# Where the FP4 rounding of h runs: two ScalarE passes and unit-matrix matmuls in place of two VectorE passes, and new hand-written orders on every engine

## The chip, the cores and the metric

One core of a Trainium2 chip runs the whole program. The metric is the device time of one execution in microseconds (us). The engines are TensorE (PE; its weight loads are PEld), VectorE (DVE), ScalarE (ACT), GpSimd (POOL) and SyncE (SP, which here only issues DMAs). Each executes its own list of instructions in the order written, and engines wait for one another through semaphores.

## The reference

x is 4 x 1024 x 128. It is layer-normalised; the result goes through a per-channel complex recurrence and through a gated feed-forward block whose operands are quantised to FP4 in blocks of 16.

```python
xn = _layernorm(x)                       # over the last 128
filt = phazor[None, :] ** t * phazor_init[None, :]
conv = ifft(fft(filt, 2L) * fft(xn, 2L))[:L]             # a long convolution per channel
attn = ((conv + last_conv * phazor ** t * phazor) * gate).real

def fp4_quant_dequant(v):                # blocks of 16 along the last axis
    scale = max(max(abs(v_block)) / 6, 1e-12)
    return GRID[searchsorted(MID, abs(v / scale))] * sign(v) * scale

g = einsum('bsk,nk->bsn', q(xn), q(w_gate))              # 128 -> 352
u = einsum('bsk,nk->bsn', q(xn), q(w_up))                # 128 -> 352
h = silu(g) * u
out = x + attn + einsum('bsk,nk->bsn', q(h), q(w_down))  # 352 -> 128
```

## The kernel before

The 4096 rows of x are 32 tiles of 128 rows. Four tiles are a group (8 groups, two per sequence); two tiles are a pair (16 pairs). The weights are quantised and transposed first; then a loop over the pairs q does all the rest.

**Per group.** ScalarE normalises x (`normalise`, L592) with the mean and inverse deviation that VectorE made. x is quantised by VectorE (block maxima, L967), GpSimd (divide, two subtractions, scale: L383, L388, L393, L398) and ScalarE (square and add a constant: L599, L604). TensorE turns the normalised and the quantised x (L750, L758), ScalarE copies both out of PSUM. For the recurrence GpSimd multiplies by a table (L421), VectorE scans (L1030), GpSimd multiplies by a second table (L436).

**Per pair.** TensorE makes gate and up (L774, L783) from f32 operands, `up` into one of two PSUM slots of two banks each (`in_slot(q)`). ScalarE takes the silu of the gate (L624). Then VectorE works on the slot of 128 x 704 elements: product (L981), block maxima (L985), scales and reciprocals (L996, L999), division (L1004). ScalarE writes `big = abs(K * h)` as bf16 (L634), VectorE rounds by `max(big, FLOOR) - h` twice (L1009 back into the slot, L1016 into `hn`), and GpSimd multiplies `hn` by the scales into `hq` (L449). TensorE turns `hq` (L809), ScalarE copies it (L630), TensorE adds x (a matmul with the unit matrix, L819), the two parts of the recurrence (L820, L822) and the down product (L830) in the bank `ps_o`, and ScalarE copies a group of four tiles out (L638) for the DMA.

**Order.** Every engine's list is written out by the loop over q: on VectorE the rounding of pair q-1, then product to division of pair q, then one scan. The next `up` into a slot waits for L1016 of the pair that held it (`s_hn`).

**Statistics.** Mean and variance come from `moments` (L911); `statistics` turns them into `rstd` and `shift` in 17 small VectorE operations in a chain, once for groups 0 and 1 (tiles of 8 columns), once for groups 2 to 7 (24 columns, L918 to L937), the second time between the division of pair 0 and the rounding of pair 0. All its operands are in SBUF.

Of the kernel before, what the change touches and what calls it, by code (L numbers as in the profile page):

```python
# [7 lines left out]
def build(nc, x_in, params_in, w_in, out):  # L8
    F32, BF16, I32 = mybir.dt.float32, mybir.dt.bfloat16, mybir.dt.int32
    ALU = mybir.AluOpType  # L10
# [4 lines left out]
    P = 128  # L15
# [21 lines left out]


    TINY = 1e-12
    NUDGE = 1.0 + 2.0 ** -22  # L40


    K = 2.0 ** 22
    FLOOR = 1.5 * K

# [3 lines left out]


# [5 lines left out]
    with ctx:  # L56
# [13 lines left out]
        w_big = sb("w_big", [P, GU], BF16)  # L70
        w_amax = sb("w_amax", [P, WB])
        w_scale = sb("w_scale", [P, WB])
# [3 lines left out]
        wd_T = sb("wd_T", [P, NCH, D])  # L76
        ident = sb("ident", [P, P])
        consts = sb("consts", [P, 4])

# [17 lines left out]
        mean = sb("mean", [P, NT])  # L97
        var = sb("var", [P, NT])
        rstd = sb("rstd", [P, NT])
        tmp = sb("tmp", [P, NT])  # L100
        shift = sb("shift", [P, NT])

        xn = [sb(f"xn{k}", [P, GT]) for k in range(3)]
        xv = [sb(f"xv{k}", [P, GT]) for k in range(3)]
        xsq = sb("xsq", [P, GT])
        xbig = [sb(f"xbig{k}", [P, GT]) for k in range(2)]
        xt = [sb(f"xt{k}", [P, GT]) for k in range(2)]
        xn_T = [sb(f"xn_T{k}", [P, GT]) for k in range(2)]
# [995 lines left out]
```

## Time and profile before

| | us |
|---|---|
| median of 2 runs | 146.94 (145.99 to 147.89) |
| the profiled execution, its own time | 146.05 |
| its span, first to last instruction | 144.2 |
| busy: PE / DVE / ACT / POOL | 113.6 / 129.1 / 93.4 / 110.8 |

The profile is of one execution. Times in its rows are us from the start of the span, single durations in the grouped rows are ns. Idle time of an engine in a grouped row stands behind the second bar, with the engine that ended it. Matmul ends are modelled, and matmuls overlap, so start-to-start distances tell more of TensorE than busy time. PEclk in the rows by stretch is the granted TensorE clock as a share of full speed.

### The profile page before, as it was taken

The page shows a single profiled execution, that of the slowest core. Times are in us where ns is not written, and L with a number is a line of the kernel's source. Part 1 is how long each engine was busy: PE and PEld are TensorE (multiplying, and loading weights), DVE is VectorE, ACT ScalarE, POOL GpSimd, SP SyncE. Part 2 cuts the span into 40 slices and gives each one's busy share as a digit, 9 for nine tenths or more (in the row PEclk, how much of TensorE's full clock was granted, in tenths as well). Part 3 has the DMA queues.
Part 4 walks back from the last instruction along what each step waited for, and adds up shares of the span by engine and source line. Part 5 has one row for each costly group of instructions (what it writes and reads, how often), then busy time and mean ns, then how long its engine had stood idle before and what let it go on. Part 6 is the DMA issues. An engine that isn't in the chain of part 4 may idle for free. (4 is left out here: it accounts for less than half of the span.)

```text
span 144.2 us, 2120 instructions
## 1 busy us (share of the span) xinstructions
PE 113.6 (79%) x641; PEld 84.8 (59%) x641; DVE 129.1 (90%) x222; ACT 93.4 (65%) x199; POOL 110.8 (77%) x127
## 2 busy tenths in 40 slices
PE   4506899630958499989989998999899899998783
PEld 4403355310534578586758776786767587787672
DVE  0899999999999995999999999999999999999950
ACT  3979747845595549828983984698378426662532
POOL 3678994991559988997999799889979995848220
PEclk9999999997589999999999999999999999999999
DMA  5970000000000000100010010001000100100202
GB/s 152 282 303 5 0 2 0 2 0 0 2 0 0 0 5 0 73 0 5 0 73 0 0 73 7 2 0 73 0 0 5 73 0 0 73 0 0 77 0 73
DMA packets 2890, 4.90 MB, mean 34 GB/s; under 512 B 448, under 2 KB 832, under 8 KB 2880
## 3 DMA queue, kind: packets, MB, share of 16 engines
q1 hardware_dynamic: 2736, 4.77, 9.4%
q8 instruction: 5, 0.08, 0.2%
q14 instruction: 5, 0.04, 0.1%
q10 hardware_dynamic: 144, 0.00, 0.1%
HBM read 2.67 MB, written 2.10 MB: 33 GB/s over the span
## 5 line engine op out<-in xcount | busy, mean ns | idle before, releaser
L774 PE MATMUL ps_g<-wg_T,xq_T 128*128 128x352 f32 x64 | 27.8, 518 | 9.4 <-ACT silu L624 9.4
L624 ACT ACTIVATE silu<-ps_g 128x352 f32<-128x352 f32 x32 | 14.7, 460 | 17.9 <-PE ps_g L774 17.9
L830 PE MATMUL ps_o<-wd_T,hq_T 128*128 128x128 f32 x174 | 24.2, 275 | 0.0
L449 POOL TENSOR_TENSOR hq<-hn,den 128x704 f32<-128x704 bf16 x15 | 20.8, 1389 | 3.7 <-DVE hn L1016 3.7
L783 PE MATMUL ps_u<-wu_T,xq_T 128*128 128x352 f32 x64 | 23.3, 486 | 0.0
L830 PEld LDWEIGHTS ps_o<-wd_T,hq_T 128*128 128x128 f32 x174 | 22.1, 194 | 0.0
L634 ACT ACTIVATE big<-ps_u 128x704 bf16<-128x704 f32 (+1 forms) x17 | 12.3, 725 | 12.8 <-DVE ps_u L1004 12.7
L774 PEld LDWEIGHTS ps_g<-wg_T,xq_T 128*128 128x128 f32 x64 | 10.4, 202 | 14.8 <-ACT silu L624 13.4
L809 PEld LDWEIGHTS ps_h<-ident,hq 128*128 128x128 f32 x96 | 12.2, 142 | 10.3 <-issue 4.6
L630 ACT COPY hq_T<-ps_h 128x384 f32<-128x384 f32 x32 | 15.1, 473 | 4.4 <-PE ps_h L809 4.4
L809 PE MATMUL ps_h<-ident,hq 128*128 128x128 f32 x96 | 16.0, 275 | 2.2 <-POOL hq L449 1.0
L388 POOL TENSOR_TENSOR xt<-xbig,xv 128x512 f32<-128x512 f32 (+1 forms) x9 | 10.4, 1155 | 8.6 <-ACT xbig L604 8.6
L592 ACT ACTIVATE xn<-x_all,shift,rstd 128x128 f32<-128x128 f32 x32 | 13.7, 489 | 4.4 <-DVE shift L937 4.4
L819 PE MATMUL ps_o<-x_all,ident 128*128 128x128 f32 x58 | 11.6, 282 | 5.1 <-issue 3.2
L1009 DVE SCALAR_TENSOR_TENSOR ps_u<-big,ps_u 128x704 f32<-128x704 bf16 (+1 forms) x17 | 14.1, 834 | 1.6 <-ACT big L634 1.5
L1004 DVE TENSOR_TENSOR ps_u<-ps_u,inv 128x704 f32<-128x704 f32 (+1 forms) x17 | 14.4, 855 | 0.6
L985 DVE TENSOR_REDUCE ps_u<-ps_u 128x44 f32<-128x704 f32 x16 | 14.4, 899 | 0.5
L819 PEld LDWEIGHTS ps_o<-x_all,ident 128*128 128x128 f32 x58 | 9.3, 191 | 9.4 <-issue 7.9
L783 PEld LDWEIGHTS ps_u<-wu_T,xq_T 128*128 128x128 f32 x64 | 11.9, 203 | 4.8 <-issue 1.2
L1016 DVE SCALAR_TENSOR_TENSOR hn<-big,ps_u 128x704 bf16<-128x704 bf16 (+1 forms) x17 | 14.3, 843 | 0.5
L981 DVE TENSOR_TENSOR ps_u<-silu,ps_u 128x704 f32<-128x704 f32 x16 | 14.2, 890 | 0.2 <-PE ps_u L783 0.2
L436 POOL TENSOR_TENSOR y_re<-g_re,out_re 128x512 f32<-128x512 f32 x8 | 10.2, 1274 | 2.4 <-DVE g_re L1030 2.4
(157 smaller groups left out, 259.4 us busy)
## 6 DMA issues: line engine op xcount, KB each, us to landing
x_all<-x_in SPq DMA_DIRECT2D x8, 256.0 KB, 6.9
out<-x_all SPq DMA_DIRECT2D x7, 256.0 KB, 2.0
w_raw<-w_in SPq DMA_DIRECT2D x1, 560.0 KB, 6.5
out<-x_all SPq DMA_DIRECT2D x1, 128.0 KB, 1.7
out<-x_all SPq DMA_DIRECT2D x2, 64.0 KB, 1.5
par<-params_in ACTq DMA_DIRECT2D x1, 3.5 KB, 3.0
```

The costliest lines, as they stand in the source:

```text
L449: pool.tensor_tensor(hq_blocks(q), hn_blocks(q), pair_scales(den[q % 4]), ALU.mult).then_inc(s_hq, 1)
L624: act.activation(silu[q % 2][:, j, :], ps_g[:, 0:I], ACT.Silu).then_inc(s_silu, 1)
L630: act.copy(hq_T[t % 3][:, :], ps_h[:, 0:NCH * P]).then_inc(s_hTc, 1)
L774: pe.matmul(ps_g[:, 0:I], x_cols(t), wg_T[:, :], start=True, stop=True).then_inc(s_gate, 1)
L783: pe.matmul(slot(q)[:, j, 0:I], x_cols(t), wu_T[:, :], start=True, stop=True).then_inc(s_up, 1)
L809: m = pe.transpose(ps_h[:, c * P:(c + 1) * P], hq[q % 3][:, j, CUT[c]:CUT[c] + P], ident[:, :])
L819: pe.matmul(o, ident[:, :], x_all[:, t, :], start=True, stop=False)
L830: m = pe.matmul(o, hq_T[t % 3][:, c * P:(c + 1) * P], wd_T[:, c, :], start=False, stop=(c == NCH - 1))
L981: dve.tensor_tensor(in_slot(q), silu[q % 2][:, :, :], in_slot(q), ALU.mult).then_inc(s_h, 1)
L985: dve.tensor_reduce(maxima(q)[:, 0:HBP].rearrange("p (j b) -> p j b", b=HB), slot_blocks(q), X_AXIS, ALU.max, apply_absolute_value=True).t ...
L1004: dve.tensor_tensor(slot_blocks(q, j0, j1), slot_blocks(q, j0, j1), pair_scales(inv[q % 2], j0, j1), ALU.mult).then_inc(s_hv, 1)
L1016: dve.scalar_tensor_tensor(hn[q % 3][:, j0:j1, :], big[q % 2][:, j0:j1, :], FLOOR, in_slot(q, j0, j1), ALU.max, ALU.subtract).then_inc(s_h ...
```

## The change

**h.** ScalarE makes two passes in place of one: `square_h` reads the slot and writes bf16, `big_h` adds a constant in bf16. TensorE then adds `+big` and `-big` to the slot by matmuls with a bf16 unit matrix and its negative, which rounds the f32 sum in PSUM. VectorE's two rounding passes are gone; instead it multiplies the slot by the scales into `hq` (`scale_h`), which GpSimd did. The next `up` into a slot now waits for `scale_h` (`s_hq`).

**Weights.** Gate and up weights are rounded in the same way, each on its own bank, and arrive by three DMAs instead of one.

**x into the output.** ScalarE copies a group of x into the output bank ahead of the sums (`open_out`, right behind `copy_out` of the group before), and TensorE leaves out its unit-matrix matmul, except for the last three tiles.

**Statistics.** The same chain is written as single steps, with its temporaries in a free corner of PSUM (`temp`); the steps stand between other VectorE work. For group 0, x is centred on GpSimd (`centre`) and its quantisation starts before `rstd` is known.

**Buffers and orders.** More buffers for most tiles (first lines of the diff), and each engine's list is now written out call by call. The last pair is handled as two halves from product to scale.

The diff, cut to its core:

```diff
@@ buffers @@
+    STAT = ((0, 2), (2, 8))
+    STAT_SLOT = (0, 1)
+    NXV, NXB, NXQ, NU, NST, NY = 4, 3, 4, 3, 3, 4
+    ND, NS, NB, NH, NHT = 4, 3, 3, 4, 10
...
@@ GpSimd @@
-            def scale_h(q):
-                pool.tensor_tensor(hq_blocks(q), hn_blocks(q), pair_scales(den[q % 4]),
-                                   ALU.mult).then_inc(s_hq, 1)
...
@@ ScalarE @@
-            def big_h(q, n, j0, j1):
-                act.wait_ge(s_hv, done(q, n))
-                act.activation(big[q % 2][:, j0:j1, :], in_slot(q, j0, j1), ACT.Abs, scale=K).then_inc(s_big, 1)
...
+            def square_h(n):
+                q, j0, j1 = UNITS[n]
...
+                act.activation(sqh[n % 2][:, j0:j1, :], in_slot(q, j0, j1), ACT.Square,
+                               scale=math.sqrt(BEND)).then_inc(s_hsq, 1)
+            def big_h(n):
+                q, j0, j1 = UNITS[n]
...
+                act.activation(big[n % NB][:, j0:j1, :], sqh[n % 2][:, j0:j1, :], ACT.Identity,
+                               bias=base_c).then_inc(s_big, 1)
+            def open_out(g):
+                act.wait_ge(s_x[g], 16)
...
+                    act.wait_ge(s_oc, g)
+                n = TG if g < NG - 1 else 1
+                act.copy(ps_o[:, 0:n * D], flat(x_all[:, g * TG:g * TG + n, :])).then_inc(s_open, 1)
...
@@ TensorE @@
-            def sum_parts(t, o):
...
-                pe.matmul(o, ident[:, :], x_all[:, t, :], start=True, stop=False)
...
+            def round_weight(n):
...
+                pe.matmul(weight_bank(n), unit[0][:, :], w_big[n][:, :], start=False, stop=False, skip_group_check=True)
+                pe.matmul(weight_bank(n), unit[1][:, :], w_big[n][:, :], start=False, stop=True,
+                          skip_group_check=True).then_inc(s_wr, 1)
...
+            def round_h(n):
+                q, j0, j1 = UNITS[n]
+                pe.wait_ge(s_big, n + 1)
+                for k in range(2):
+                    for j in range(j0, j1):
+                        m = pe.matmul(slot(q)[:, j, 0:I], unit[k][:, :], big[n % NB][:, j, :],
+                                      start=False, stop=(k == 1), skip_group_check=True)
+                m.then_inc(s_hr, 1)
...
+            def sum_parts(t):
...
+                pe.wait_ge(s_yre, g + 1)
+                pe.wait_ge(s_yim, g + 1)
+                if t <= NT - TG:
+                    pe.wait_ge(s_open, g + 1)
...
+                pe.matmul(out_cols(t), in_tiles(y_re[g % NY])[:, j, :], ident[:, :], start=False, stop=False,
+                          is_transpose=True, skip_group_check=True)
+                pe.matmul(out_cols(t), in_tiles(y_im[g % NY])[:, j, :], ident[:, :], start=False, stop=True,
+                          is_transpose=True, skip_group_check=True).then_inc(s_sum, 1)
...
@@ VectorE, statistics @@
-            def statistics(g0, g1, n):
...
-                dve.tensor_tensor(tmp[:, ts], bn[:, ts, 1], bn[:, ts, 4], ALU.subtract).then_inc(s_ln, 1)
-                dve.tensor_tensor(var[:, ts], bn[:, ts, 2], bn[:, ts, 5], ALU.add).then_inc(s_ln, 1)
-                dve.tensor_tensor(mean[:, ts], bn[:, ts, 1], bn[:, ts, 4], ALU.add).then_inc(s_ln, 1)
...
-                ln_step(dve.tensor_tensor(var[:, ts], tmp[:, ts], var[:, ts], ALU.add))
...
+        def temp(n, k):
+            w = (STAT[n][1] - STAT[n][0]) * TG
+            return slot(STAT_SLOT[n])[:, 1, 384 + k * w:384 + (k + 1) * w]
...
+            def stat_sum(n):
...
+                dve.tensor_tensor(temp(n, 0), bn[:, ts, 1], bn[:, ts, 4], ALU.add).then_inc(s_stat[n], 1)
...
+            def stat_diff(n):
...
+                dve.tensor_tensor(temp(n, 1), bn[:, ts, 1], bn[:, ts, 4], ALU.subtract).then_inc(s_stat[n], 1)
...
+            def stat_diff2(n):
...
+                dve.tensor_tensor(gap[:, ts], bn[:, ts, 1], bn[:, ts, 4], ALU.subtract).then_inc(s_stat[n], 1)
...
+            def stat_m2(n):
...
+                dve.scalar_tensor_tensor(temp(n, 2), bn[:, ts, 2], D * 1e-5, bn[:, ts, 5], ALU.add,
+                                         ALU.add).then_inc(s_stat[n], 1)
...
+            def stat_var(n):
...
+                dve.scalar_tensor_tensor(temp(n, 2), temp(n, 2), 1.0 / D, gap_sq[:, ts], ALU.mult,
+                                         ALU.add).then_inc(s_stat[n], 1)
...
@@ VectorE, weights and h @@
-            def round_w():
...
-                dve.scalar_tensor_tensor(w_v, w_big[:, :], FLOOR, w_v, ALU.max, ALU.subtract).then_inc(s_wstep, 1)
-                dve.wait_ge(s_wstep, 4)
-                dve.scalar_tensor_tensor(w_v, w_big[:, :], FLOOR, w_v, ALU.max, ALU.subtract).then_inc(s_wstep, 1)
...
-            def shift_h(q, n, j0, j1):
...
-                dve.scalar_tensor_tensor(in_slot(q, j0, j1), big[q % 2][:, j0:j1, :], FLOOR, in_slot(q, j0, j1),
-                                         ALU.max, ALU.subtract).then_inc(s_ht, 1)
...
-            def shift_back_h(q, n, j0, j1):
...
-                dve.scalar_tensor_tensor(hn[q % 3][:, j0:j1, :], big[q % 2][:, j0:j1, :], FLOOR, in_slot(q, j0, j1),
-                                         ALU.max, ALU.subtract).then_inc(s_hn, 1)
...
+            def scale_weight(n):
+                dve.wait_ge(s_wr, n + 1)
+                dve.tensor_tensor(blocks(w_q[:, W_COLS[n]]), blocks(weight_bank(n)),
+                                  spread(w_den[:, weight_blocks(n)]), ALU.mult).then_inc(s_wq, 1)
...
+            def scale_h(n):
+                q, j0, j1 = UNITS[n]
+                dve.wait_ge(s_hr, n + 1)
+                if q >= NH:
+                    dve.wait_ge(s_hT, PAIR * (q - NH + 1))
+                dve.tensor_tensor(hq_blocks(q, j0, j1), slot_blocks(q, j0, j1),
+                                  pair_scales(den[q % ND], j0, j1), ALU.mult).then_inc(s_hq, 1)
...
```

Three places show what moved. First VectorE behind the division of pair 0, where the second statistics begin; before (`tmp`, `var`, `rstd` are SBUF tiles of the statistics):

```order
L999 RECIPROCAL inv<-den 128x44
L1004 TENSOR_TENSOR ps_u<-ps_u,inv 128x2x352
L918 TENSOR_TENSOR tmp<-bn 128x24
L919 TENSOR_TENSOR var<-bn 128x24
L920 TENSOR_TENSOR mean<-bn 128x24
L922 SCALAR_TENSOR_TENSOR tmp<-tmp 128x24
L925 TENSOR_SCALAR var<-var 128x24
L928 TENSOR_TENSOR var<-tmp,var 128x24
L929 TENSOR_SCALAR rstd<-var 128x24
L932 TENSOR_TENSOR tmp<-rstd 128x24
L933 SCALAR_TENSOR_TENSOR tmp<-tmp,var 128x24
L935 SCALAR_TENSOR_TENSOR rstd<-tmp,rstd 128x24
```

Now, with `ps_u` as target of the temporaries:

```order
L1545 TENSOR_TENSOR ps_u<-silu,ps_u 128x2x352
L1414 TENSOR_TENSOR ps_u<-bn 128x24
L1418 TENSOR_TENSOR ps_u<-bn 128x24
L1422 TENSOR_TENSOR gap<-bn 128x24
L1426 SCALAR_TENSOR_TENSOR ps_u<-bn 128x24
L1551 TENSOR_REDUCE ps_u<-ps_u 128x44
L1432 SCALAR_TENSOR_TENSOR gap_sq<-ps_u,gap 128x24
L1438 SCALAR_TENSOR_TENSOR ps_u<-ps_u,gap_sq 128x24
L1568 TENSOR_SCALAR den<-ps_u 128x44
L1444 TENSOR_SCALAR rstd<-ps_u 128x24
L1596 COPY ps_u<-vec 128x1
L1455 TENSOR_TENSOR ps_u<-ps_u,rstd 128x24
```

The chain no longer stands in one piece behind the division (L1004): it begins behind the product of pair 0 (L1545), between the passes on h, and ends ahead of the product of pair 1.

Second, VectorE in the loop, from one division to the next; before:

```order
L1004 TENSOR_TENSOR ps_u<-ps_u,inv0 128x2x352
L1030 SCALAR_TENSOR_TENSOR g_re1<-ps_u,turned,u_re1 128x512
L1009 SCALAR_TENSOR_TENSOR ps_u<-big0,ps_u 128x2x352
L1016 SCALAR_TENSOR_TENSOR hn2<-big0,ps_u 128x704
L981 TENSOR_TENSOR ps_u<-silu1,ps_u 128x2x352
L985 TENSOR_REDUCE ps_u<-ps_u 128x44
L996 TENSOR_SCALAR den3<-ps_u 128x44
L999 RECIPROCAL inv1<-den3 128x44
L1004 TENSOR_TENSOR ps_u<-ps_u,inv1 128x2x352
```

Now, from one product to the next (L1590 is `scale_h`, of the pair before):

```order
L1545 TENSOR_TENSOR ps_u<-silu2,ps_u 128x2x352
L1551 TENSOR_REDUCE ps_u<-ps_u 128x44
L1590 TENSOR_TENSOR hq0<-ps_u,den0 128x704
L1568 TENSOR_SCALAR den1<-ps_u 128x44
L1609 SCALAR_TENSOR_TENSOR g_re1<-ps_u,turned,u_re1 128x512
L1577 RECIPROCAL inv1<-den1 128x44
L1582 TENSOR_TENSOR ps_u<-ps_u,inv1 128x2x352
L1545 TENSOR_TENSOR ps_u<-silu0,ps_u 128x2x352
```

The two passes L1009 and L1016 on `big` are gone, and one pass `hq<-ps_u,den` (L1590) stands behind the maxima of the next pair.

Third, ScalarE from the rounding operand of one pair to that of the next; before (`big`, L634):

```order
L634 ACTIVATE big1<-ps_u 128x704
L638 COPY x_all<-ps_o 128x512
L624 ACTIVATE silu1<-ps_g 128x352
L630 COPY hq_T0<-ps_h 128x384
L624 ACTIVATE silu1<-ps_g 128x352
L630 COPY hq_T1<-ps_h 128x384
L617 COPY xq_T1<-ps_x 128x512
L592 ACTIVATE xn1<-x_all,shift,rstd 128x128 x2
L634 ACTIVATE big0<-ps_u 128x704
```

Now (`sqh` is `square_h`, L786; `big` from `sqh` is `big_h`, L794; `ps_o<-x_all` is `open_out`, L804):

```order
L786 ACTIVATE sqh0<-ps_u 128x704
L773 ACTIVATE silu2<-ps_g 128x352
L794 ACTIVATE big0<-sqh0,consts 128x704
L779 COPY hq_T9<-ps_h 128x384
L809 COPY x_all<-ps_o 128x512
L692 ACTIVATE turned<-g_im2,vec 128x1
L804 COPY ps_o<-x_all 128x512
L699 ACTIVATE turned<-g_re2,turned,cos_t 128x1
L759 COPY xn_T0<-ps_x 128x4x128
L779 COPY hq_T0<-ps_h 128x384
L786 ACTIVATE sqh1<-ps_u 128x704
L794 ACTIVATE big1<-sqh1,consts 128x704
```

One instruction per pair became two, each waiting for the one ahead, and `open_out` stands behind the copy of the output bank with one small operation between.

## Rows read from the trace of the kernel before

**Rows 1.** The page, busy us, share of the span and instructions of each engine.

```profile
PE 113.6 (79%) x641; PEld 84.8 (59%) x641; DVE 129.1 (90%) x222; ACT 93.4 (65%) x199; POOL 110.8 (77%) x127
```

**Rows 2.** Busy time by stretch between starts of product rows, columns as headed.

```profile
core 0: us, PE busy (x) PEld busy (x) DVE busy (x) ACT busy (x) POOL busy (x), PEclk, DMA share, GB/s
...
22.33:35.49 13.16, 6.54 (x26) 3.59 (x26) 12.57 (x24) 8.32 (x17) 8.86 (x8) 0.94 0.00 1
...
43.94:99.43 55.49, 49.25 (x307) 38.21 (x305) 52.26 (x69) 39.59 (x85) 51.02 (x44) 1.00 0.05 20
99.43:132.82 33.39, 30.65 (x201) 24.62 (x200) 32.48 (x43) 19.25 (x41) 27.40 (x22) 1.00 0.05 17
132.82:144.20 11.38, 7.48 (x58) 6.47 (x56) 5.98 (x12) 4.25 (x11) 2.17 (x2) 1.00 0.14 48
```

**Rows 3.** Timeline (start, us, engine, line, operation) from the first product to the second.

```profile
22.33 0.90 DVE L981 TENSOR_TENSOR ps_u<-silu,ps_u 128x704 f32<-128x704 f32 x1 [0.22 <-PE ps_u L783]
...
27.53 1.17 DVE L928 TENSOR_TENSOR var<-tmp,var 128x24 f32<-128x24 f32 x1
...
28.61 1.27 POOL L421 TENSOR_TENSOR u_im<-xn_T,in_im 128x512 f32<-128x512 f32 x1
28.73 1.19 DVE L929 TENSOR_SCALAR rstd<-var 128x24 int32<-128x24 int32 x1
...
33.67 0.18 DVE L937 SCALAR_TENSOR_TENSOR shift<-mean,rstd 128x24 f32<-128x24 f32 x1
...
35.49 0.89 DVE L981 TENSOR_TENSOR ps_u<-silu,ps_u 128x704 f32<-128x704 f32 x1
```

**Rows 4.** VectorE groups by form: busy us, mean ns, idle before.

```profile
L985 DVE TENSOR_REDUCE ps_u<-ps_u 128x44 f32<-128x704 f32 x16 | 14.4, 899 | 0.5
...
L1004 DVE TENSOR_TENSOR ps_u<-ps_u,inv 128x704 f32<-128x704 f32 x15 | 13.5, 899 | 0.5
L1016 DVE SCALAR_TENSOR_TENSOR hn<-big,ps_u 128x704 bf16<-128x704 bf16 x15 | 13.3, 887 | 0.5
L1009 DVE SCALAR_TENSOR_TENSOR ps_u<-big,ps_u 128x704 f32<-128x704 bf16 x15 | 13.1, 875 | 1.5 <-ACT big L634 1.5
...
L999 DVE RECIPROCAL inv<-den 128x44 f32<-128x44 f32 x11 | 4.7, 428 | 0.4
...
L996 DVE TENSOR_SCALAR den<-ps_u 128x44 f32<-128x44 f32 x11 | 2.2, 197 | 0.3
...
L1004 DVE TENSOR_TENSOR ps_u<-ps_u,inv 128x352 f32<-128x352 f32 x2 | 1.0, 528 | 0.0
...
L962 DVE TENSOR_TENSOR w_q<-ps_u,w_scale 128x768 f32<-128x768 f32 x1 | 1.0, 956 | 0.0
```

**Rows 5.** ScalarE groups by form, same columns.

```profile
L634 ACT ACTIVATE big<-ps_u 128x704 bf16<-128x704 f32 x15 | 11.4, 760 | 12.3 <-DVE ps_u L1004 12.2
...
L604 ACT ACTIVATE xbig<-xsq,consts 128x512 f32<-128x512 f32 x7 | 5.1, 722 | 0.2
...
L638 ACT COPY x_all<-ps_o 128x512 f32<-128x512 f32 x7 | 4.1, 586 | 2.6 <-PE ps_o L830 2.4
...
L604 ACT ACTIVATE xbig<-xsq,consts 128x256 f32<-128x256 f32 x2 | 1.0, 508 | 0.1
```

**Rows 6.** Timeline of TensorE in the loop, start and us.

```profile
80.42 1.35 PE L783 MATMUL ps_u<-wu_T,xq_T 128*128 128x352 f32 x4
81.61 0.38 PE L819 MATMUL ps_o<-x_all,ident 128*128 128x128 f32 x2
81.83 0.28 PE L820 MATMUL ps_o<-ident,y_re 128*128 128x128 f32 x1
```

**Rows 7.** The page, costliest groups: GpSimd's scaling of h.

```profile
L449 POOL TENSOR_TENSOR hq<-hn,den 128x704 f32<-128x704 bf16 x15 | 20.8, 1389 | 3.7 <-DVE hn L1016 3.7
```

**Rows 8.** Timeline at the end: VectorE's last instruction and the last copy out.

```profile
138.29 0.78 DVE L1068 TENSOR_TENSOR hq<-hn,den 128x352 f32<-128x352 bf16 x1
...
142.01 0.27 ACT L720 COPY x_all<-ps_g 128x128 f32<-128x128 f32 x1 [0.57 <-PE ps_g L830]
```

More of the change, by code:

```diff
@@ new lines, in _ @@
+            divide_h(0)
+            stat_newton(1, 1, 0)
+            stat_newton(1, 1, 1)
+            stat_newton(1, 1, 2)
+            stat_newton(1, 2, 0)
+            stat_newton(1, 2, 1)
+            stat_newton(1, 2, 2)
+            stat_shift(1)
+            product(1)
+            decay_column(1)
+            maxima_h(1)
+            maxima_x(2)
+            scale_h(0)
+            scales(1)
+            scales_x(2)
+            inverses(1)
+            inverses_x(2)
+            divide_h(1)
@@ new lines, in _ @@
+            maxima_x(3)
+            product(2)
+            maxima_h(2)
+            scales(2)
+            inverses(2)
+            scale_h(1)
+            divide_h(2)
+            scan_im(0, 3)
+            scan_re(0, 3)
+            product(3)
+            maxima_h(3)
+            scales(3)
+            scale_h(2)
+            inverses(3)
+            divide_h(3)
+            maxima_x(4)
+            product(4)
+            maxima_h(4)
+            scales(4)
+            inverses(4)
+            scale_h(3)
@@ new lines, in _ @@
+            divide_h(4)
+            scan_im(1, 5)
+            product(5)
+            maxima_h(5)
+            scale_h(4)
+            scales(5)
+            scan_re(1, 5)
+            inverses(5)
+            divide_h(5)
+            product(6)
+            maxima_x(5)
+            maxima_h(6)
+            scales(6)
+            inverses(6)
+            scale_h(5)
+            scan_re(2, 6)
+            divide_h(6)
+            product(7)
+            scan_im(2, 7)
+            maxima_h(7)
+            scales(7)
@@ new lines, in _ @@
+            scale_h(6)
+            inverses(7)
+            divide_h(7)
+            maxima_x(6)
+            product(8)
+            maxima_h(8)
+            scales(8)
+            scale_h(7)
+            inverses(8)
+            scan_re(3, 8)
+            scan_im(3, 8)
+            divide_h(8)
+            product(9)
+            scan_re(4, 9)
+            maxima_h(9)
+            scale_h(8)
+            scales(9)
+            inverses(9)
+            divide_h(9)
+            product(10)
+            scan_im(4, 10)
@@ new lines, in _ @@
+            maxima_x(7)
+            maxima_h(10)
+            scales(10)
+            scale_h(9)
+            inverses(10)
+            divide_h(10)
+            product(11)
+            maxima_h(11)
+            scales(11)
+            scale_h(10)
+            scan_re(5, 11)
+            inverses(11)
+            divide_h(11)
+            scan_im(5, 12)
+            product(12)
+            maxima_h(12)
+            scale_h(11)
+            scales(12)
+            inverses(12)
+            divide_h(12)
@@ new lines, in _ @@
+            product(13)
+            maxima_h(13)
+            scale_h(12)
+            scales(13)
+            inverses(13)
+            scan_re(6, 13)
+            scan_im(6, 13)
+            divide_h(13)
+            product(14)
+            scan_re(7, 14)
+            maxima_h(14)
+            scales(14)
+            scale_h(13)
+            scan_im(7, 14)
+            inverses(14)
+            product(15)
+            divide_h(14)
+            maxima_h(15)
+            scales(15)
+            product(16)
```

1806 lines of the change are left out of this document (1201 added, 605 removed).

## The prediction

> **What bounds the kernel now.** I read first the busy shares of the engines: VectorE is busy for 129.1 of 144.2 us, no other engine above 113.6 [rows 1]. Then the busy time by stretch, cut at the starts of products, since each pair begins with one [rows 2]. There are four parts. The front, to the first product, takes 22.33 us [rows 3]. From the first product to the second it takes 13.16. Fourteen steps of a pair lead from there, 35.49, to the last product at 132.82: 97.33 us, 6.95 each. The tail takes 11.38. In the stretch 43.94 to 99.43, eight pairs, VectorE is busy 52.26 of 55.49 us, and in the next, five pairs, 32.48 of 33.39: it is the bound there. The others are not far: per pair of the first of these stretches (divide by 8) VectorE has 6.53 us, GpSimd 6.38, TensorE 6.16, ScalarE 4.95; in the second (by 5) 6.50, 5.48, 6.13 and 3.85. So the question is less what VectorE loses than what the other engines then allow.
>
> The third view is the timeline between the first two products [rows 3]. The chain of pair 0 (3.3 us, worked out below) ends near 25.7; the last step of the statistics starts at 33.67. Seventeen operations on 24 columns fill this: the last takes 0.18 us, but two others 1.17 and 1.19. The second of them ran from 28.73 to 29.92 beside a GpSimd operation from 28.61 to 29.88: it ended 0.04 us after that one. These long ones are waits for GpSimd, not work, although VectorE counts as busy for 12.57 of the 13.16 us [rows 2].
>
> **The loop, per pair.** VectorE loses two passes, 0.875 and 0.887 us, and gains `scale_h`. That one has no row; the nearest are the division (PSUM in, broadcast scales from SBUF, 0.899) and the scaling of the weights from PSUM into SBUF (0.956 for 768 columns, 0.88 for 704) [rows 4]. I take 0.89; 0.88 and 0.90 are the ends. So VectorE goes from 6.53 to 5.66, in the second stretch from 6.50 to 5.63.
>
> GpSimd loses 1.39 [rows 7]: 6.38 becomes 4.99, and it is no bound any more.
>
> ScalarE gains a second pass on h and half a copy of the output bank. The first pass on h keeps its form (PSUM to bf16, 0.760). The second has no row: the same operation with the same constant takes 0.722 for 512 columns and 0.508 for 256 in f32 [rows 5], 0.84 ns per column, so 0.88 for 704; between 0.72, if 704 cost no more than 512, and 0.99, in proportion. `open_out` is the mirror of the copy out, 0.586 per group, 0.29 per pair. ScalarE goes from 4.95 to 6.12, and from 3.85 to 5.02.
>
> TensorE loses the unit-matrix product of x. Two tiles cost 2 x 0.22 us by the starts at 81.61 and 81.83 [rows 6], so 0.44 goes. It gains four bf16 matmuls of 352 columns. An f32 one is two instructions each; four of these start in the 1.19 us from 80.42 to 81.61, 0.30 each [rows 6]. A bf16 one is one instruction, so four cost between 0 and 1.19; I take the middle, 0.60. The Trainium skill ("TensorE: Matmul & The Clock Gate", section "Back-to-back issue gap") gives N / 2.4 + 2.5 ns per matmul at full clock, which as an estimate is 0.60 for the four; the sum by it would be the same, and no row here shows it. Busy time of TensorE becomes 6.16 - 0.44 + 0.60 = 6.32, but as matmul ends are modelled, part of that is the tail behind each stream, and a denser engine has fewer tails.
>
> So three engines stand at 5.7 to 6.3 per pair where one stood at 6.5. The step can't be below ScalarE's 6.12 where x is still handled, and with in-order lists of three nearly equal engines some waiting is left. I take 6.4, just above the largest busy sum, for all 14 steps: 89.6 us instead of 97.3. The ends are 6.0 (ScalarE's sum for nine steps, VectorE's for five, every wait hidden: 5.95) and 7.0 (0.6 us of waiting per step).
>
> At this place a rule speaks against the change. What the rows show first: over the same 704 columns ScalarE's pass takes 0.760 us, VectorE's 0.875 and 0.887 [rows 4, 5]. The Trainium skill ("ScalarE: Activation LUTs", section "Rules for kernel authors") says that max, add and mul belong on VectorE, which it calls up to three times as fast in bf16 with one source. By that rule the passes moved would gain nothing and the step stay at 6.95, the time at 142.8. These passes have two sources and touch PSUM, and for them the rows say the opposite.
>
> **Between the first two products.** The pair's own chain is product 0.90, maxima 0.90, scales 0.20, reciprocal 0.43, division 0.90: 3.3 [rows 3, 4]. The 17 operations at 0.18 to 0.20 add 3.2, gaps and two small copies 0.3. Their temporaries are now in PSUM, so what could wait for GpSimd is less. With no wait it is 6.8; with all waits kept 13.2. I take one wait of 1.2, like the rows at 27.53 and 28.73: 8.0. The Trainium skill ("SBUF — State Buffer", section "Who interferes with whom") says that a VectorE instruction with two SBUF inputs contends with GpSimd, and with at most one does not, outside certain modes; the rows agree, as the two long ones have all their operands in SBUF. By the rule four of the 17 (both inputs from `bn`) can still wait, up to 4.8 us, and the time would be 3.6 later than mine.
>
> **Front and tail.** In the front VectorE loses the two rounding passes on the weights, but the first product waits for the chain division, ScalarE, rounding, scaling, transposes, copies, gate, silu, which has as many links as before. I leave 22.3, with 21 and 24 as ends.
>
> The tail, from the product of the first half of the last pair. On VectorE two half products, two half maxima and two half divisions at 0.53 [rows 4] are 3.2; two scales and reciprocals at 0.2 and 0.3, estimated for 22 columns from the rows for 44, are 1.0; the whole division and scaling of pair 14 are 1.8: 6.0. Behind the last division come the half square 0.46 and half constant 0.59 (slopes of [rows 5]), rounding and hand-overs 0.6 and the half scaling 0.53: 2.2. From the end of the last scaling (139.07) to the start of the last copy it was 2.94 [rows 8]; the work there is the same, 2.9. The copy takes 0.27, and from its end, 142.28, to the end of the span it was 1.92. In all 13.3, against 11.4: the halves are serial, and the trip through ScalarE and TensorE is longer than two VectorE passes. The ends are 12 and 14.5.
>
> **Sum.** 22.3 + 8.0 + 89.6 + 13.3 = 133.2 us of span. The profiled execution took 146.05, 1.85 more than its span, so **135.1 us**. The median of the runs shown is 146.94, 0.9 above that execution. A measurement of this kernel can tell some 2% from no change: below 144.0 is faster, above 149.9 slower.
>
> **Rivals.** (1) *Waits are hidden entirely.* The lists overlap several pairs and the buffers are deeper, which speaks for it; three engines at 90 to 100% speak against. With 5.95 per step, 83.3, the time is 128.8. Chance 0.13.
>
> (2) *The trip of h is exposed.* VectorE's `scale_h` stands in its list behind other work of the next pair; if ScalarE, filled to 6.1, reaches `square_h` late, VectorE waits there, everything behind it too, and ScalarE then waits for the division. At 0.6 to 1.2 us of waiting per step beyond 6.4 the time is 143.5 to 152. For it: ScalarE has silu, copies, x and h in one list, so every late piece delays the rest. Against: between a division and its scaling stand a product, maxima and mostly a scan, 2 to 3 us. Chance 0.12, three quarters of it within 2%.
>
> (3) *Slower.* The same place, but as a ring: two passes, four matmuls and their hand-overs are 0.76 + 0.88 + 0.60 + 0.2 = 2.4 us, and if nothing covers them a step is 5.66 + 2.4 = 8.1, 113.4 for 14, and the time 158.9. It decides for slower from a step of 7.46, that is when 1.8 of the 2.4 are exposed at every pair. The lists as written cover more, so chance 0.05.
>
> (4) *The statistics keep their waits*, so that part of the change does nothing: 13.2 in place of 8.0, the time 140.3. This lies in my range; I count it with the forecast.
>
> **Numbers.** The forecast, 130.5 to 140.5, has 0.70. Range 128.5 to 143.5: low end rival 1, high end a step of 7.0. Faster 0.83 (forecast and rival 1), same 0.09 (most of rival 2), slower 0.08 (rival 3 and the rest).
>
> **What would show it.** Right: first product near 22, second near 30, later products 6.2 to 6.6 apart, ScalarE and TensorE busy above 90% in the loop, GpSimd near 75%. In the waits of VectorE, `scale_h` waiting for TensorE should sum to under 8 us. The forecast is wrong if the four matmuls take well over 0.6 a pair, if the second product comes after 34, or if ScalarE's two passes take over 1.8 together.

## The result and the profile after

The change takes 130.64 us (median, 130.29 to 131.19) against 145.98 (145.28 to 148.22) for the kernel before in the same comparison: a ratio of 0.897, 95% interval 0.895 to 0.900. The forecast was 135.1, the range 128.5 to 143.5. The profiled execution of the change took 129.34 us, its span 127.5. The executions fall into groups by their mean granted clock (six took 130.64 to 131.19 at 0.947, five 130.29 to 130.56 at 0.987, the profiled one, the shortest, is at 0.960), so differences under 2 us are read by stretch below.

The page of the changed kernel, busy us of each engine, answers to [rows 1]:

```profile
PE 111.1 (87%) x657; PEld 83.9 (66%) x657; DVE 107.9 (85%) x217; ACT 108.6 (85%) x226; POOL 90.8 (71%) x117
```

VectorE lost 21 us, GpSimd 20; ScalarE gained 15. TensorE went down by 2.5, although it was given more work than was taken from it.

The same kernel by stretch, cut at the starts of products as in [rows 2] (front, first to second product, second to third, eight steps, five steps, tail):

```profile
core 0: us, PE busy (x) PEld busy (x) DVE busy (x) ACT busy (x) POOL busy (x), PEclk, DMA share, GB/s
0.00:22.60 22.60, 13.36 (x52) 8.53 (x53) 16.69 (x72) 17.13 (x39) 18.76 (x51) 0.85 0.34 119
22.60:29.07 6.47, 3.58 (x13) 1.71 (x11) 6.20 (x24) 5.31 (x10) 5.52 (x10) 1.00 0.01 3
29.07:35.36 6.29, 5.83 (x21) 3.28 (x21) 5.58 (x13) 5.83 (x14) 1.84 (x5) 0.73 0.00 0
35.36:82.36 47.00, 45.96 (x281) 35.29 (x282) 44.76 (x60) 46.46 (x98) 41.21 (x36) 1.00 0.05 18
82.36:113.14 30.78, 30.63 (x200) 24.28 (x199) 28.07 (x37) 25.93 (x52) 22.35 (x20) 1.00 0.07 26
113.14:127.50 14.36, 11.73 (x97) 10.77 (x96) 6.65 (x16) 7.97 (x18) 1.12 (x1) 1.00 0.12 39
```

Against before, stretch for stretch: first to second product 13.16 to 6.47 (-6.7), second to third 8.45 to 6.29 (-2.2), eight steps 55.49 to 47.00 (-8.5), five steps 33.39 to 30.78 (-2.6), tail 11.38 to 14.36 (+3.0), front +0.3; in sum -16.7. In the eight steps (5.88 each) ScalarE is busy 99% of the time, TensorE 98%, VectorE 95%. In the five (6.16 each) TensorE stands at 99.5%.

The groups of the parts that were priced, answering to [rows 4, 5]: line, engine, operation, shapes, count, busy us, mean ns, idle before.

```profile
L1590 DVE TENSOR_TENSOR hq<-ps_u,den 128x704 f32<-128x704 f32 x15 | 13.2, 878 | 0.5 <-PE ps_u L1147 0.4
...
L794 ACT ACTIVATE big<-sqh,consts 128x704 bf16<-128x704 bf16 x15 | 13.4, 894 | 0.3
...
L786 ACT ACTIVATE sqh<-ps_u 128x704 bf16<-128x704 f32 x15 | 11.5, 769 | 2.0 <-DVE ps_u L1582 1.8
...
L804 ACT COPY ps_o<-x_all 128x512 f32<-128x512 f32 x7 | 4.2, 600 | 0.6 <-ACT x_all L809 0.4
```

TensorE's timeline in the loop (start, us), with the four bf16 products of one pair and the products behind them:

```profile
60.67 0.76 PE L1147 MATMUL ps_u<-big,unit 128*128 128x352 bf16 x4
61.26 0.83 PE L1191 MATMUL ps_o<-wd_T,hq_T 128*128 128x128 f32 x6
```

From start to start 0.59 us. And the waits of VectorE from 35.36 to 113.14 us (tile, releaser, us in total, times, longest):

```profile
DVE ps_u L1545 <- PE ps_u L1140: 2.6, 4, 1.3
DVE g_im L1623 <- issue: 0.7, 2, 0.4
DVE ps_u L1529 <- PE ps_u L1140: 0.5, 2, 0.3
DVE hq L1590 <- PE ps_u L1147: 0.4, 1, 0.4
```

In 78 us VectorE waits 4.2. `scale_h`, behind the trip of h through ScalarE and TensorE, waits 0.4 of that.

### The profile page after: what moved, and what is told of

Read it like the earlier page. It is cut to its first block, busy times and chain, and to the rows that moved or that the text cites. A ratio compares the mean times of both kernels' runs of the same rounds, so it can differ in the third digit from the quotient of the medians.

```text
span 127.5 us, 2333 instructions
## 1 busy us (share of the span) xinstructions
PE 111.1 (87%) x657; PEld 83.9 (66%) x657; DVE 107.9 (85%) x217; ACT 108.6 (85%) x226; POOL 90.8 (71%) x117
## 4 chain that ended last, share of the span: by engine, by line
PE 64%; ACT 14%; DVE 7%; issue 5%; POOL 5%; DMA 2%; ACTq 0%; POOLq 0%
PE ps_o L1191 15%; PE ps_g L1125 11%; PE ps_u L1140 10%; PE ps_h L1159 7%; PE ps_u L1147 5%; ACT xn L734 3%; POOL xc L428 3%; PE ps_o L1179 3%; PE ps_o L1181 2%; DMA par<-params_in 2%; PE ps_x L1099 2%; PE ps_x L1110 2%; ACT sqh L786 2%; PE ps_o L1063 1%; PE ps_o L1064 1%
## 5 line engine op out<-in xcount | busy, mean ns | idle before, releaser
L1125 PE MATMUL ps_g<-wg_T,xq_T 128*128 128x352 f32 x64 | 25.6, 483 | 0.6 <-ACT xq_T L766 0.5
L1590 DVE TENSOR_TENSOR hq<-ps_u,den 128x704 f32<-128x704 f32 (+1 forms) x17 | 14.2, 837 | 3.0 <-PE ps_u L1147 2.8
L1545 DVE TENSOR_TENSOR ps_u<-silu,ps_u 128x704 f32<-128x704 f32 (+1 forms) x17 | 14.3, 843 | 2.7 <-PE ps_u L1140 2.6
L503 POOL TENSOR_TENSOR u_im<-xn_T,in_im 128x512 f32<-128x512 f32 x8 | 10.2, 1274 | 7.1 <-ACT xn_T L759 7.1
L794 ACT ACTIVATE big<-sqh,consts 128x704 bf16<-128x704 bf16 (+1 forms) x17 | 14.6, 858 | 0.4
L1551 DVE TENSOR_REDUCE ps_u<-ps_u 128x44 f32<-128x704 f32 (+1 forms) x17 | 14.4, 847 | 0.3
L786 ACT ACTIVATE sqh<-ps_u 128x704 bf16<-128x704 f32 (+1 forms) x17 | 12.5, 733 | 2.0 <-DVE ps_u L1582 1.8
L1147 PE MATMUL ps_u<-big,unit 128*128 128x352 bf16 x64 | 13.0, 325 | 0.7 <-ACT big L794 0.7
L1125 PEld LDWEIGHTS ps_g<-wg_T,xq_T 128*128 128x128 f32 x64 | 10.2, 195 | 4.3 <-issue 2.2
L511 POOL TENSOR_TENSOR y_re<-g_re,out_re 128x512 f32<-128x512 f32 x8 | 10.2, 1275 | 2.1 <-DVE g_re L1609 2.1
L451 POOL TENSOR_TENSOR xt<-xbig,xv 128x512 f32<-128x512 bf16 (+1 forms) x9 | 9.5, 1060 | 2.5 <-ACT xbig L751 2.4
L519 POOL TENSOR_TENSOR y_im<-g_im,out_im 128x512 f32<-128x512 f32 x8 | 10.2, 1273 | 1.1 <-DVE g_im L1623 1.0
```

Of the source, the lines that this page charges most:

```text
L786: act.activation(sqh[n % 2][:, j0:j1, :], in_slot(q, j0, j1), ACT.Square, scale=math.sqrt(BEND)).then_inc(s_hsq, 1)
L794: act.activation(big[n % NB][:, j0:j1, :], sqh[n % 2][:, j0:j1, :], ACT.Identity, bias=base_c).then_inc(s_big, 1)
L1125: pe.matmul(ps_g[:, 0:I], x_cols(t), wg_T[:, :], start=True, stop=True).then_inc(s_gate, 1)
L1147: m = pe.matmul(slot(q)[:, j, 0:I], unit[k][:, :], big[n % NB][:, j, :], start=False, stop=(k == 1), skip_group_check=True)
L1551: dve.tensor_reduce(maxima(q, j0)[:, j0 * HB:j1 * HB].rearrange("p (j b) -> p j b", b=HB), slot_blocks(q, j0, j1), X_AXIS, ALU.max, apply_ ...
```

## The experiments

The theory after the result: the loop became shorter because VectorE and GpSimd gave work to TensorE and ScalarE, and now three engines (ScalarE, TensorE, VectorE) stand within 0.3 us per step in the eight steps; the statistics became shorter because their operands left SBUF. Rivals: new orders and buffers did it, or one engine alone binds now. A step is the distance from one product to the next. The edits are shown shortened: `..` stands for arguments, and one line for a call that stands at every pair. All stretches below are from the profiled execution of each kernel, us:

| kernel | span | first to second product | second to third | eight steps | five steps | tail |
|---|---|---|---|---|---|---|
| before | 144.2 | 13.16 | 8.45 | 55.49 | 33.39 | 11.38 |
| changed | 127.5 | 6.47 | 6.29 | 47.00 | 30.78 | 14.36 |
| old rounding in the changed kernel | 140.8 | 6.32 | 7.29 | 53.66 | 34.79 | 15.84 |
| no rounding of h | 126.0 | 6.31 | 7.01 | 46.40 | 29.52 | 13.84 |
| no unit matrix products of h | 127.9 | 6.33 | 8.45 | 46.46 | 29.92 | 14.09 |
| no second ScalarE pass | 128.6 | 6.47 | 8.20 | 46.48 | 30.57 | 14.25 |
| x opened by TensorE | 134.0 | 6.47 | 8.16 | 48.98 | 32.66 | 15.21 |
| second maxima on VectorE | 136.5 | 7.12 | 7.04 | 52.05 | 32.93 | 14.46 |
| statistics in SBUF | 131.7 | 8.69 | 7.96 | 46.93 | 30.78 | 14.37 |
| before, statistics in PSUM | 141.0 | 10.20 | 8.45 | 55.36 | 33.40 | 11.46 |
| y added on GpSimd | 129.0 | 6.32 | 8.45 | 46.60 | 31.17 | 13.61 |
| TensorE kept busy | 127.0 | 6.48 | 5.63 | 47.09 | 30.79 | 14.33 |
| kept busy, y added | 126.0 | 6.40 | 5.63 | 47.09 | 30.52 | 13.64 |

The column "second to third" varies from 5.63 to 8.45 for a reason of its own (the clock, below). Small effects are therefore read from the other columns.

**Old rounding in the new frame.** Was it the moved work or the new orders?

```diff
-    act.activation(sqh[..], in_slot(q, j0, j1), ACT.Square, ...)
-    act.activation(big[..], sqh[..], ACT.Identity, bias=base_c)
+    act.activation(big[..], in_slot(q, j0, j1), ACT.Abs, scale=K)
-    round_h(n)                                   # TensorE
-    dve.tensor_tensor(hq.., slot.., den.., ALU.mult)
+    dve.scalar_tensor_tensor(slot.., big.., FLOOR, slot.., ALU.max, ALU.subtract)
+    dve.scalar_tensor_tensor(hn.., big.., FLOOR, slot.., ALU.max, ALU.subtract)
+    pool.tensor_tensor(hq.., hn.., den.., ALU.mult)
```

> The changed kernel with the rounding of h as before: one ScalarE pass, two VectorE passes, GpSimd scales; the last pair's halves scaled on VectorE. Buffers, statistics, and orders of everything else stay those of the change. Theory (the loop gained because VectorE lost 0.87 us and GpSimd 1.39 per pair): the step from the second to the last product goes from 6.0 back to 6.6 to 7.0, with VectorE and GpSimd both above 90% busy there, and the time is 138 to 143. Rival (the new orders and deeper buffers gained it): the step stays under 6.3, the time under 134.

144.17 us (ratio to before 0.988, 0.983 to 0.994); the step 6.84. The theory's time was 138 to 143, so it came out worse still, and the tail is the longest of all at 15.84. Its windows of the two long stretches:

```profile
36.51:90.17 53.66, 44.43 (x249) 32.23 (x250) 51.67 (x68) 42.55 (x92) 50.95 (x44) 1.00 0.04 16
90.17:124.96 34.79, 29.46 (x180) 22.45 (x178) 32.30 (x43) 21.29 (x44) 30.18 (x26) 1.00 0.06 23
```

VectorE (third) is busy 96 and 93%, GpSimd (fifth) 95 and 87%; over 90% was expected of both throughout. With these orders and buffers but the old division of work, nothing of the loop's 11 us is gained (88.45 against 88.88 for the thirteen steps). The orders of the change were written for its own division of work, so this says that they do not gain alone, not that they are needless. Nor does it part VectorE from GpSimd: both get their work back here, and before the change GpSimd was busy 51.02 us of the eight steps, VectorE 52.26 [rows 2].

**Work taken away.**

```diff
-    round_h(n)                                   # no unit matrix products: scale_h waits for big_h
```

> The changed kernel without the four unit matrix products per pair (the rounding itself is left out; ScalarE's two passes stay and scale_h waits for them): TensorE loses 0.60 us per pair. Theory (TensorE binds in the last five steps, ScalarE beside it in the eight before): 82 to 113 us shrinks by 1.5 to 2.5 us, the eight steps before by under 1, the tail by about 1; time 126.5 to 128.5 against 130.6. Rival (TensorE binds everywhere): 14 x 0.6 = 8.4 less, 122. Rival (ScalarE binds everywhere): within 1 us of 130.6.

129.64 us (ratio 0.888, 0.884 to 0.891). That is above the theory's 126.5 to 128.5, and by the time alone it fits the rival in which ScalarE binds everywhere; the next run speaks against that one. The eight steps lose 0.5, the tail 0.3, the five 0.9 where 1.5 to 2.5 was expected: in all 1.7 of the 8.4 that TensorE no longer does.

```diff
-    big_h(n)                                     # the unit matrix products take sqh
```

> The changed kernel without ScalarE's second pass on h (the unit matrix products take the squares, so that nothing is rounded): ScalarE loses 0.89 us per pair. Theory (TensorE stands 0.1 us behind ScalarE in the middle of the loop and binds at its end): the eight steps from 35 to 82 us shrink by 0 to 1.5 us, the last five by nothing, the tail by 0.5; time 128.5 to 130.3. Rival (ScalarE binds): 5 to 8 us less, below 126.

128.63 us (ratio 0.880, 0.874 to 0.885). That ratio rests on three runs of 128.44 to 128.63 at a mean granted clock of 0.960, where the change took 129.34; two more took 130.44 and 130.66 at 0.947, where the change took 130.64 to 131.19. At the same clock the gain is thus 0.6 to 0.8 between medians. By stretch (the trace is of a run at 0.947): 0.5, 0.2 and 0.1 less. ScalarE's busy time fell by 11 us and bought under 1, as the theory had it.

```diff
-    square_h(n); big_h(n); round_h(n)            # scale_h waits for divide_h
```

> The changed kernel with the rounding of h left out whole (no square, no constant, no unit matrix products; scale_h follows the division): ScalarE loses 1.66 and TensorE 0.60 us per pair, VectorE nothing. Theory (three engines stand within 0.5 us of each other): VectorE, 5.6 us per pair, now binds, the step is 5.6 to 5.8 instead of 6.0, VectorE above 96% busy, the time 124 to 127.5. Rival (ScalarE and TensorE alone bind and VectorE has room): the step falls by more than 0.5 us, the time under 122.

128.37 us (ratio 0.882, 0.877 to 0.887): 0.9 above the upper end of the theory's 124 to 127.5, and far from the rival's 122. The step is 5.92 over all 14, above the theory's 5.6 to 5.8; it is 5.80 in the eight and 5.90 in the five. The two windows:

```profile
36.24:82.64 46.40, 42.77 (x249) 32.19 (x250) 44.58 (x61) 36.45 (x83) 40.43 (x36) 1.00 0.05 18
82.64:112.16 29.52, 28.13 (x179) 22.48 (x179) 27.82 (x38) 18.19 (x41) 22.38 (x20) 1.00 0.07 27
```

In the eight steps VectorE is 96% busy, TensorE 92%, the others under 90%. All three runs with work taken away end at 46.40 to 46.48 us there, whichever engine was relieved, and in each VectorE is busy 44.6 to 44.7. That points to VectorE's list as the next limit, 0.08 us per step behind the present one.

**Work added.** If three engines stand together, added work shows at once, on whichever it lies.

```diff
-    act.copy(ps_o[:, 0:n * D], x_all[..])        # open_out
+    pe.matmul(ps_o[:, 0:n * D], ident, x_all[..], start=True, stop=True)
```

> The changed kernel with one part undone: TensorE, not ScalarE, puts x into the output bank, with one unit matrix product of 512 columns per group. TensorE gains 0.43 us per pair, ScalarE loses 0.29. Theory (TensorE binds or is 0.1 us from it): 4 to 6 us slower, 134.5 to 136.5. Rival (ScalarE binds): 1 to 3 us faster, 128 to 129.5.

135.53 us (ratio 0.928, 0.923 to 0.933), 4.9 more, as the theory had it. The five steps, at 6.53, hold no free time on TensorE (second number of the row below):

```profile
86.13:118.79 32.66, 32.66 (x207) 25.85 (x206) 28.12 (x37) 24.56 (x48) 22.36 (x20) 1.00 0.07 25
```

```diff
+    dve.tensor_reduce(spare.., slot_blocks(q, j0, j1), X_AXIS, ALU.max, ...)
```

> The changed kernel with one VectorE pass more per pair: the block maxima of h are taken twice, once into a spare tile, 0.90 us. Theory (VectorE is busy 5.6 of 5.9 us and stands beside the other two): the step rises by 0.5 to 0.8 us, VectorE above 97% busy, the time 138 to 142. Rival (VectorE has room): the step rises by under 0.3 us, the time stays under 135.

139.13 us (ratio 0.956, 0.948 to 0.964); the step 6.57, 0.57 more for 0.90 of work. In the eight steps (52.05) VectorE is busy 50.76, 97.5%. So VectorE's distance to the limit is about 0.3 us per step, and it binds from there on. The rival of room on VectorE falls. The row of the eight steps:

```profile
37.06:89.11 52.05, 48.49 (x281) 35.13 (x282) 50.76 (x68) 47.68 (x99) 41.28 (x37) 1.00 0.05 16
```

**The statistics.**

```diff
-            return slot(STAT_SLOT[n])[:, 1, 384 + k * w:384 + (k + 1) * w]
+            return stat_tmp[n][:, k * w:(k + 1) * w]          # in SBUF
```

> The changed kernel with one thing undone: the statistics' temporaries lie in SBUF again, in the same steps and the same order. Theory (the waits for GpSimd vanished because most operands now are in PSUM): single steps of the second batch take 0.8 to 1.2 us again where GpSimd works beside them, the second product starts at 31 to 36 instead of 29.1, and the time is 133 to 137 against 130.6. Rival (the waits vanished because the steps now stand between other work, and because GpSimd has other work at that time): the second product stays within 0.5 us of 29.1 and the time within 0.7 us of 130.6.

133.58 us (ratio 0.916, 0.910 to 0.921); the second product at 31.66. VectorE's timeline there (start, us), and the GpSimd operations beside the three steps:

```profile
25.86 1.05 DVE L1439 SCALAR_TENSOR_TENSOR stat_tmp<-stat_tmp,gap_sq 128x24 f32<-128x24 f32 x1
...
27.16 1.02 DVE L1456 TENSOR_TENSOR stat_tmp<-stat_tmp,rstd 128x24 f32<-128x24 f32 x1
...
28.44 0.90 DVE L1458 SCALAR_TENSOR_TENSOR stat_tmp<-stat_tmp,rstd 128x24 f32<-128x24 f32 x1
```

```profile
25.71 1.16 POOL L452 TENSOR_TENSOR xt<-xbig,xv 128x512 f32<-128x512 bf16 x1 [0.94 <-ACT xbig L752]
...
26.95 1.19 POOL L458 TENSOR_TENSOR xt<-xbig,xt 128x512 f32<-128x512 bf16 x1
...
28.25 1.05 POOL L465 TENSOR_TENSOR xv<-xt,den_x 128x512 f32<-128x512 f32 x1
```

The step that starts at 27.16 ends at 28.18, 0.04 after the GpSimd operation that starts at 26.95 and ends at 28.14; the other two also end 0.04 after theirs. In the changed kernel the same three steps take 0.19, 0.19 and 0.17 us. The stretch is 8.69 against 6.47: 2.2 of the 4.2 by which the span is longer. Another 1.7 lie in the next stretch, which the clock rules (below). The rival (no effect of the memory) falls.

```diff
-                    statistics(2, NG, 3)
+                    statistics_in_psum(2, NG, 3)     # same chain, temporaries in ps_h[:, 384:456]
```

> The kernel before with one part of the change alone: the second batch of the statistics (17 operations, in one chain as before) with its temporaries in a free corner of a PSUM bank. Theory (the operand's memory decides): the stretch from the first to the second product falls from 13.2 to 7 to 9 us, and the time from 146.0 to 140 to 142. Rival (the order decides): the stretch stays above 12 and the time within 1 us of 146.

142.76 us (ratio 0.983, 0.976 to 0.989). The stretch fell to 10.2, not to 7 to 9, and the time stayed above 140 to 142: I had forgotten that the stretch also holds the two old rounding passes, 1.7 us. The rival (above 12) did not come either. The statistics themselves, from the first step's start to the first rounding pass, went from 8.07 (25.70 to 33.77) to 5.12 (25.48 to 30.60). Of its 17 steps two are long:

```profile
25.48 1.04 DVE L947 TENSOR_TENSOR ps_h<-bn 128x24 f32<-128x24 f32 x1
...
26.66 1.28 DVE L950 SCALAR_TENSOR_TENSOR ps_h<-bn 128x24 f32<-128x24 f32 x1
27.85 0.17 DVE L954 SCALAR_TENSOR_TENSOR var<-ps_h,tmp 128x24 f32<-128x24 f32 x1
28.06 0.19 DVE L955 SCALAR_TENSOR_TENSOR ps_h<-ps_h,var 128x24 f32<-128x24 f32 x1
28.28 0.18 DVE L956 TENSOR_SCALAR rstd<-ps_h 128x24 int32<-128x24 int32 x1
```

Both long ones read two SBUF operands. The 13 steps that read PSUM take 0.17 to 0.19 each although GpSimd works through nearly all of that time. So of the 6.7 us that the stretch lost, the operands' memory accounts for 2.9 (2.2 in the run before this one, which undoes it in the new order), the two rounding passes for 1.7. The other 2.0 are what is left over; I put them down to the order, with steps that stand beside other work and less GpSimd work at that time (5.5 busy in place of 8.9), but no run changes the order alone.

**A faster version, first try.**

```diff
+    pool.tensor_tensor(y_re[..], y_re[..], y_im[..], ALU.add)          # groups 4 to 7
-    pe.matmul(out_cols(t), y_im.., ident, is_transpose=True, ...)      # those groups
-    pe.matmul(out_cols(t), ident, x_all[:, t, :], start=True, ...)     # tiles 29 to 31
+    dve.tensor_copy(last_bank(t), x_all[:, t, :])
```

> An attempt to be faster: for the last four groups GpSimd adds the two parts of the recurrence, so TensorE makes one product per tile instead of two (16 x 0.12 us less), and VectorE, idle there, puts x into the banks of the last three tiles (3 x 0.22 less). Theory (TensorE binds from 82 us to the end): 2.0 to 2.6 us faster, 128 to 128.7. Rival (the chain through the last scale and copies sets the end, or the late additions delay TensorE): within 0.6 us of 130.6 or slower.

129.61 us (ratio 0.888, 0.881 to 0.896), neither the theory's 128 to 128.7 nor the rival's 130 or more; at the same mean granted clock it is 0.2 to 0.4 below the change. In this version x does not reach the output in one tile; its work is the same. The tail lost 0.75, but the five steps became 0.4 longer. VectorE's waits from 84 us on show why; the first is there in the change too (2.1 in its five steps), the second is new:

```profile
DVE ps_u L1557 <- PE ps_u L1152: 2.2, 3, 1.4
...
DVE g_re L1621 <- POOL u_re L497: 0.7, 1, 0.7
```

The additions had pushed the last `u_re` back on GpSimd; the last scan waited for it, and with it the list of VectorE.

**The clock between the second and third product.** In the profiled execution of the change the granted clock falls to half behind an idle TensorE. PE, then PEclk, at two places (columns as in the windows above):

```profile
26.20:29.20 3.00, 0.01 (x1) 0.02 (x1) 2.76 (x13) 1.92 (x4) 2.92 (x5) 1.00 0.00 0
...
30.00:33.00 3.00, 2.73 (x9) 1.20 (x8) 2.88 (x8) 2.62 (x7) 0.00 (x0) 0.52 0.00 0
```

In the first try above, whose lists are the same up to there, the stretch from the second to the third product ran at 0.60 on average instead of 0.73, and took 8.45 us instead of 6.29. So the 2.2 us by which the change's profiled execution beats the kernel before in this stretch are no sure gain. Hence the test:

```diff
+    for _n in range(24):
+        pe.transpose(ps_x[:, 0:P], ident[:, :], ident[:, :])     # between turn_weight(2) and turn_xq(1, 1)
```

> The changed kernel plus 24 transposes of the unit matrix into an idle bank, put on TensorE where it stood idle from 26.2 to 29.2 us (between the turned down weights and the turned x of group 1); nothing reads them. Theory (the granted clock falls to half at about 30 us because TensorE had been idle just before, and the stretch after that pays for it): the clock stays at 1.00 from 29 to 38 us, the stretch from the second to the third product takes 5.5 to 6.3 us where it took 6.3 to 8.4 with the fall, and the time is 127.5 to 129.3 against 130.6. Rival (the fall has another cause, or that stretch waits for something else): the clock falls as before and the time stays within 0.6 us of 130.6.

128.91 us (128.84 to 129.04; ratio 0.886, 0.882 to 0.890). TensorE's timeline and windows:

```profile
26.11 2.78 PE L1198 MATMUL ps_x<-ident 128*128 128x128 f32 x24
29.29 0.65 PE L1110 MATMUL ps_x<-ident,xv 128*128 128x128 f32 x4 [0.41 <-POOL xv L464]
```

```profile
29.16:34.79 5.63, 4.34 (x20) 2.61 (x20) 5.47 (x12) 5.63 (x14) 1.73 (x5) 1.00 0.00 0
```

The clock stays at 1.00, TensorE needs 4.34 us for what took 5.83, and the stretch is now ScalarE's (5.63 of 5.63). Between medians that is 1.7 us less for work that nobody reads; between the two profiled executions only 0.5, since that of the change is its shortest. The Trainium skill ("TensorE: Matmul & The Clock Gate", section "Why this matters for your kernels") advises to leave no long idle gap between bursts of products; these rows agree.

**Both together**, with the last `u_re` ahead of the additions, and the last bank's transposes ordered so that x stays.

> An attempt to beat both: the 24 transposes of the run beside this one, and GpSimd adding the two parts of the recurrence for the last four groups, now with the last demodulation ahead of the additions so that VectorE's scan no longer waits for it, and VectorE putting x into the banks of the last three tiles. Expected 0.8 to 1.8 us less than the run with the transposes alone: the last five steps fall from 6.16 to 6.0 or less, the tail from 14.4 to 13.6. Rival (VectorE and the chain of the last scalings set the end, not TensorE): no more than 0.4 us less than that run.

127.97 us (127.87 to 128.41; ratio 0.880, 0.876 to 0.884): the fastest here, 2.7 below the change, 0.9 below the run with the transposes alone. The tail is 13.64 as expected, but the five steps only came to 6.10, not to 6.0.

## Why the prediction was right, and where it missed

**Where the time went, and the sign: right.** VectorE was the bound, and with the work on h back on VectorE and GpSimd the thirteen steps take 88.45 us again. How much VectorE's relief would have gained with GpSimd left as it was, no run shows. Per pair VectorE was to go to 5.66 and 5.63; it went to 5.60 and 5.61. Rival 2 (exposed trip) and rival 3 (ring) did not happen: `scale_h` waits 2.8 us in the whole kernel, 2.4 of them in the tail.

**The step: 6.4 forecast, 6.0 measured (84.07 / 14); the missed term, 5.5 us in all.** The working took the largest busy sum, TensorE's 6.32, as a floor and added waiting. Both parts failed. Over the thirteen steps TensorE is busy 76.6 us, 5.9 per step. The price of the four products was right (0.59 measured); the 6.16 to which it was added was not a price. From start to start a product of 352 columns takes 0.30 us in the loop, one of 128 columns 0.11, a bf16 one of 352 columns 0.15. By these the products in the thirteen steps come, as an estimate, to 75 us in both kernels, while TensorE counts as busy for 79.9 before and 76.6 after: the modelled ends with nothing behind them shrank from some 5 us to 2. The working named this effect and did not use it. And the sum stays at 75 although 0.16 per pair was to be added, because work moved out: the thirteen steps hold the down products of 27 tiles before and of 24 after, the tail those of 5 and of 8. ScalarE's 6.12 was 5.81 in the eight steps. And the waiting was near nothing: rival 1, at 5.95 per step and 0.13, was the right size for the loop. It was underrated because three engines above 90% looked like mutual waiting, and VectorE waits 4.2 us in 78.

**The signs that were named.** The second product came at 29.07 (near 30), the two ScalarE passes take 1.66 together (under 1.8). Later products are 4.97 to 7.13 apart, not 6.2 to 6.6, and GpSimd is busy 82% of the thirteen steps, not near 75%. The median lies only 0.1 us inside the lower end of the forecast's band of 130.5 to 140.5, and it does so because the tail and the front came out longer than forecast; that the band held is in part luck.

**Which engine binds: half right.** "ScalarE and TensorE above 90%" holds for the thirteen steps together (93 and 98%); in the last five ScalarE is at 84%. That each of them could be relieved for under 2 us while an addition to TensorE or VectorE costs 5 to 8.5 was not foreseen.

**First to second product: 8.0 forecast, 6.47 measured.** One long wait was assumed; one step took 0.82 (L1422) and another 0.35. The term was too large because the steps were added one behind another, while in the new order a step that does not need the one ahead starts 0.10 to 0.14 us behind it, one that does 0.20 to 0.23.

```profile
23.38 0.35 DVE L1414 TENSOR_TENSOR ps_u<-bn 128x24 f32<-128x24 f32 x1
...
23.79 0.82 DVE L1422 TENSOR_TENSOR gap<-bn 128x24 f32<-128x24 f32 x1
```

By the Trainium skill ("SBUF — State Buffer", section "Who interferes with whom") four steps could wait; two did in the changed kernel, and two in the kernel before with PSUM temporaries. The prediction let both long steps of the kernel before count for the rule of two inputs, but the one of 1.19 [rows 3] has a single SBUF operand, and with a PSUM operand it takes 0.18. The rule's exception for certain modes could cover it; no row shows the mode.

**The rule on ScalarE** ("ScalarE: Activation LUTs", section "Rules for kernel authors", of the Trainium skill) spoke against the move. The runs decide against it here: with the passes on VectorE, and the scaling on GpSimd, the kernel takes 13.5 us more.

**Tail: 13.3 forecast, 14.36 measured**, near its upper end. The sum followed VectorE and ScalarE; but TensorE enters the tail with a backlog of down products and is busy 11.73 of 14.36 us, against 7.48 before. With 1.5 us less work on it the tail was 0.7 shorter (the first try).

**Front: 22.3 forecast, 22.60 measured.** The 1.85 around the span came out as 1.84. The stretch from the second to the third product, which the working treated as a plain step, was in fact ruled by the clock.

So the errors were of one sign in the loop (5.5) and the statistics (1.5), and of the other in the tail and front (1.4). Together they are the 5.8 us by which the profiled execution is below the forecast.

**Open.** In the last five steps nothing brought the step below 5.90, though in that run (no rounding) VectorE was busy only 5.56 of it. TensorE was busy 5.63 of it; a chain through the scans, GpSimd and ScalarE's state turns may also set it. Neither was tested. Nor was it tested what decides at which mean clock an execution runs.

## What to carry to other kernels

When one engine binds and another can do the same pass at the same price, moving the pass pays until the engines are level; from there, taking work away buys next to nothing and adding it costs some two thirds of its price (0.57 of 0.90 us per step on VectorE), so price a moved pass on the engine that receives it. Busy sums of modelled products are no floor: re-price TensorE by start-to-start distances. Keep small VectorE temporaries in PSUM while GpSimd works, and look for idle TensorE just ahead of a dense stretch.

## What was not expected of the hardware

- Three microseconds without a product (26.2 to 29.2 us) were followed by some 3 us at half clock; 24 unread transposes removed that.
- A higher mean granted clock did not mean a shorter time: the change took 129.34 us at 0.960 and 130.29 to 130.56 at 0.987.
- Rounding 704 columns by four bf16 products costs TensorE 0.59 us, less than either VectorE pass that it replaces (0.875, 0.887 [rows 4]).
